# Pair cosines moved into the interaction stage, split attention outputs, and a rewritten measuring stage in a five-stage complex attention kernel

**Trace summary.** One profiled execution on the slowest core, in us unless ns is written; L12 is line 12 of the kernel. 1 busy time (PEld: TensorE's weight loads), 2 busy tenths in 40 slices (PEclk: granted clock), 3 DMA queues, 4 the chain that ended last, 5 costly groups with the idle time before them and its releaser, 6 DMA issues. The chain is left out here.

```text
span 1650.8 us, 27522 instructions
## 1 busy us (share of the span) xinstructions
PE 1412.6 (86%) x10097; PEld 1304.6 (79%) x10097; DVE 1026.9 (62%) x1671; ACT 800.6 (48%) x1295; POOL 244.4 (15%) x91
## 2 busy tenths in 40 slices
PE   6899979989989989965999999999994357777775
PEld 5799969989989989965988988888883246666664
DVE  5600167888788788773433433434424999999974
ACT  4323366675666666544433433424322855565522
POOL 2400032332233223232200200200000000000002
PEclk9999999999999999987999999999997577778887
DMA  6233210111111130004322423414124311110011
GB/s 217 86 117 123 105 64 36 64 64 51 64 64 51 64 114 38 38 26 128 107 73 72 131 54 87 117 51 102 52 83 142 113 50 53 62 63 28 6 58 51
DMA packets 56944, 126.57 MB, mean 77 GB/s; under 512 B 4864, under 2 KB 27712, under 8 KB 54720
## 3 DMA queue, kind: packets, MB, share of 16 engines
q1 hardware_dynamic: 54720, 117.55, 21.9%
q0 software_dynamic: 2176, 8.39, 1.4%
HBM read 75.07 MB, written 50.86 MB: 76 GB/s over the span
## 5 line engine op out<-in xcount | busy, mean ns | idle before, releaser
L67 PE MATMUL bank<-hT_hi,fold_hi 128*128 x768 | 220.9, 288 | 8.5 <-DVE fold_lo L861 5.7
L68 PE MATMUL bank<-hT_lo,fold_hi 128*128 x768 | 218.0, 284 | 0.0
L69 PE MATMUL bank<-hT_hi,fold_lo 128*128 x768 | 218.0, 284 | 0.0
L67 PE MATMUL bank<-out_hi,woT_hi 128*128 128x256 f32 x512 | 150.2, 293 | 11.7 <-DVE out_lo L1155 7.5
L67 PEld LDWEIGHTS bank<-hT_hi,fold_hi 128*128 128x128 f32 x768 | 148.1, 193 | 12.3 <-issue 6.4
L67 PE MATMUL bank<-intT_hi,attn_hi 128*128 128x512 f32 x384 | 151.1, 393 | 7.2 <-DVE attn_lo L1163 6.3
L68 PE MATMUL bank<-intT_lo,attn_hi 128*128 128x512 f32 x384 | 150.5, 392 | 0.0
L69 PE MATMUL bank<-intT_hi,attn_lo 128*128 128x512 f32 x384 | 150.2, 391 | 0.0
L68 PEld LDWEIGHTS bank<-hT_lo,fold_hi 128*128 128x128 f32 x768 | 148.2, 193 | 0.0
L69 PEld LDWEIGHTS bank<-hT_hi,fold_lo 128*128 128x128 f32 x768 | 148.1, 193 | 0.0
L68 PE MATMUL bank<-out_lo,woT_hi 128*128 128x256 f32 x512 | 146.0, 285 | 0.0
(11 more groups left out here) (227 smaller groups left out, 3759.6 us busy)
## 6 DMA issues: line engine op xcount, KB each, us to landing
attended<-oT SPq DMA_DIRECT2D x17, 1024.0 KB, 3.9
out_in<-attended SPq DMA_DIRECT2D x64, 256.0 KB, 6.9
states<-z_out SPq DMA_DIRECT2D x16, 1024.0 KB, 4.7
folded_weights<-fold_out SPq DMA_DIRECT2D x32, 384.0 KB, 2.3
carry<-folded_weights SPq DMA_DIRECT2D x32, 384.0 KB, 4.9
z_in<-states SPq DMA_DIRECT2D x5, 2048.0 KB, 8.0
carry<-states SPq DMA_DIRECT2D x3, 2048.0 KB, 8.7
int_rows<-in_L_rec_int_Wr POOLq DMA_DIRECT2D x4, 1024.0 KB, 5.8
```

The costliest lines, as they stand in the source:

```text
L67: nc.tensor.matmul(out, lh, rh, start=first, stop=False)
L68: nc.tensor.matmul(out, lh, rl, start=False, stop=False)
L69: return nc.tensor.matmul(out, ll, rh, start=False, stop=last)
```

**Old kernel.**

| | before |
|---|---|
| median of 3 runs | 1652.84 us (1651.5 to 1653.5) |
| profiled execution, its own time | 1652.45 us |
| its span in the profile | 1650.8 us |
| PE busy | 1412.6 us (86%) |
| DVE busy | 1026.9 us (62%) |
| ACT busy | 800.6 us (48%) |
| POOL busy | 244.4 us (15%) |
| DMA packets | 56944, 126.57 MB, mean 77 GB/s |

**Computes.**

```python
out_r = einsum('bhnm,bhmd->bhnd', w, vr)          # and out_i with vi
attn_r = out_r @ Wo_r.T + bo_r                    # and attn_i
R = einsum('bnd,ned->bne', attn_r, int_Wr) - einsum('bnd,ned->bne', attn_i, int_Wi)
I = einsum('bnd,ned->bne', attn_r, int_Wi) + einsum('bnd,ned->bne', attn_i, int_Wr)
phase = arctan2(Ii * Rj - Ri * Ij, Ri * Rj + Ii * Ij)
f = cos(phase) * strength[..., None]
sup_r = einsum('bijd,bjd->bd', f, R)              # and sup_i with I
norm = sqrt(sum(sup_r ** 2 + sup_i ** 2, axis=-1, keepdims=True) + 1e-08)
mr = sup_r / norm @ meas_Mr.T - sup_i / norm @ meas_Mi.T
mi = sup_r / norm @ meas_Mi.T + sup_i / norm @ meas_Mr.T
amp = sqrt(mr ** 2 + mi ** 2)
out = gelu(layernorm(amp @ post_W.T + post_b, post_g, post_be))
```

**Modification.**

- Attend: the outputs are split into high and low halves before they are stored, so that twice the bytes are written; the interact stage loads the halves, through GpSimd's queue, and splits nothing.
- Interact: z is stored with its squared magnitude as a third part. From the second state on, each tile of z is paired with the same tile of earlier states, loaded back from DRAM: 36 of the 48 cosines (6 pairs by 8 tiles) are computed here and stored in DRAM. The loops are unrolled. The sums of weight rows move from GpSimd to VectorE, and the weight rows of the last stage and its first tile are loaded ahead.
- Measure: 12 late cosines are computed (pair (2, 3) of each tile, and pair (1, 3) of tiles 4 to 7), and the others are loaded. The root of a magnitude product comes from Ln and Exp with one Newton step. The amplitudes of a tile are turned behind the superposition of the next one, and the layer norm of a tile is done inside the loop over the tiles.

The core of the diff. The functions with the same names in the two stages belong to the stage in which they stand; products, cosines, gains and the loop over the tiles at the end are VectorE's, and the loop with supT_hi is ScalarE's:

```diff
+        oT_ = sb("oT_split", [P, 2, HC, N, TQ], F32R)
...
-                wait_apart(sp, freed["dve"], done(j_t - 1, it, "dve"))
-                sp.dma_start(o_dram[bass.ds(it, 1)].rearrange("a p h n t -> (a p) (h n t)"),
-                             oT[:].rearrange("p h n t -> p (h n t)")).then_inc(s_out, 16)
+                wait_apart(sp, s_split, it + 2)
+                sp.dma_start(f32(o_dram[bass.ds(it, 1)]).rearrange("a p s h n t -> (a p) (s h n t)"),
+                             f32(oT_[:]).rearrange("p s h n t -> p (s h n t)")).then_inc(s_out, 16)
...
+            def outputs_hi(it, moved):
+                act.wait_ge(freed["dve"], moved)
+                act.wait_ge(s_out, (it + 1) * 16)
+                nc.scalar.activation(oT_[:, 0], oT[:], ACT.Identity).then_inc(s_ohi, 1)
             def low_products(it, fill, jobs):
-                act.wait_ge(s_out, (it + 1) * 16)
+                act.wait_ge(s_split, it + 1)
...
+                outputs_hi(it, done(j_t - 1, it, "dve"))
...
+            def outputs_lo(it):
+                dve.wait_ge(s_ohi, it + 1)
+                nc.vector.tensor_tensor(oT_[:, 1], oT[:], f32(oT_[:, 0]), ALU.subtract).then_inc(s_split, 1)
...
+def paired_early(i, j, tile):
+    return j < N - 1 or i == 0 or (i == 1 and tile < TILES - 4)
...
+            def load_other(j):
+                s, k, b, i = JOBS[j]
+                at_least(sp, s_dot, j - 1)
+                at_least(sp, s_p, j - 1)
+                sp.wait_ge(s_st[k], 16 * (i * NQ + step_of(s)[1] + 1))
+                sp.dma_start(other[:, j % 2], z_dram[i, rows_of(s, k)]).then_inc(s_other[j % 2], 16)
...
+            def store_z(s, k):
+                sp.wait_ge(s_m, TT * s + k + 1)
+                sp.dma_start(z_dram[step_of(s)[0], rows_of(s, k)], z[:, k]).then_inc(s_st[k], 16)
...
+            def load_out(s):
+                n, q = step_of(s)
+                at_least(pool, s_af, n_a * s)
+                for x in range(2):
+                    for ri in range(RI):
+                        for hh in range(HC):
+                            src = o_view[q, :, ri * HD:(ri + 1) * HD, x, hh, n, :].rearrange("c p t -> p c t")
+                            pool.dma_start(o_[x][hh * HD:(hh + 1) * HD, ri], src).then_inc(s_oin, 16)
...
+            def product(s):
+                n, q = step_of(s)
+                pe.wait_ge(s_alo, 3 * (s + 1))
+                pe.wait_ge(s_tlo, turn_0(n + 1))
                 for t in range(TT):
-                    for i in range(3):
+                    at_least(pe, s_m, TT * (s - 1) + t + 1)
...
+            def squares(s, t):
+                act.wait_ge(s_z, 2 * (TT * s + t) + 2)
+                nc.scalar.activation(z[:, t, 2], z[:, t, 0], ACT.Square)
+                nc.scalar.activation(banks[ZB + 3 * t][:], z[:, t, 1], ACT.Square).then_inc(s_sq, 1)
...
+            def logs(s, k):
+                j0 = first_job(s, k)
+                for b, _ in enumerate(others(s, k)):
+                    act.wait_ge(s_p, j0 + b + 1)
+                    at_least(act, s_c, done_in_place(j0 + b))
+                    nc.scalar.activation(inv[:, b], prod[:, b], ACT.Ln, bias=tiny2[:]).then_inc(s_inv, 1)
+            def root_inverses(s, k):
+                for b, _ in enumerate(others(s, k)):
+                    act.wait_ge(s_inv, stepped(s, k, b, 0, 3))
+                    nc.scalar.activation(inv[:, b], inv[:, b], ACT.Exp, scale=-0.5).then_inc(s_inv, 1)
+            def inverse_squares(s, k):
+                j0 = first_job(s, k)
+                for b, _ in enumerate(others(s, k)):
+                    act.wait_ge(s_inv, stepped(s, k, b, 1, 3))
+                    at_least(act, s_cst[b], 16 * earlier_in_place(j0 + b))
+                    nc.scalar.activation(cos[:, b], inv[:, b], ACT.Square).then_inc(s_inv, 1)
...
+            def dot_products(s, k, b):
+                j = first_job(s, k) + b
+                dve.wait_ge(s_other[j % 2], 16 * (j // 2 + 1))
+                dve.wait_ge(s_z, 2 * (TT * s + k) + 2)
+                at_least(dve, s_c, done_in_place(j))
+                nc.vector.tensor_tensor(dots[b][:], z[:, k, 0:RI], other[:, j % 2, 0:RI], ALU.mult).then_inc(s_dot, 1)
+            def mag2_products(s, k, b):
+                j = first_job(s, k) + b
+                dve.wait_ge(s_other[j % 2], 16 * (j // 2 + 1))
+                dve.wait_ge(s_m, TT * s + k + 1)
+                at_least(dve, s_c, done_in_place(j))
+                nc.vector.tensor_tensor(prod[:, b], z[:, k, 2], other[:, j % 2, 2], ALU.mult).then_inc(s_p, 1)
...
+            def cosines(s, k):
+                j0, b_n = first_job(s, k), len(others(s, k))
+                for b in range(b_n):
+                    dve.wait_ge(s_inv, stepped(s, k, b, 2, 3))
+                    nc.vector.scalar_tensor_tensor(out=cos[:, b], in0=prod[:, b], scalar=TINY * TINY, in1=cos[:, b],
+                                                   op0=ALU.add, op1=ALU.mult).then_inc(s_newt, 1)
+                for b in range(b_n):
+                    dve.wait_ge(s_newt, stepped(s, k, b, 0, 2))
+                    nc.vector.scalar_tensor_tensor(out=inv[:, b], in0=cos[:, b], scalar=3.0, in1=inv[:, b],
+                                                   op0=ALU.subtract, op1=ALU.mult).then_inc(s_newt, 1)
+                for b in range(b_n):
+                    dve.wait_ge(s_x, j0 + b + 1)
+                    dve.wait_ge(s_newt, stepped(s, k, b, 1, 2))
+                    nc.vector.tensor_tensor(cos[:, b], dots[b][:, 0], inv[:, b], ALU.mult).then_inc(s_c, 1)
...
+            for s in range(STEPS + 2):
+                n, q = step_of(s)
+                turning = s < STEPS and q == 1
+                if 2 <= s:
+                    state(s - 2, 1)
+                if 1 <= s <= STEPS:
+                    attn_lo(s - 1, 0)
+                if 2 <= s:
+                    mag2(s - 2, 1)
+                if turning:
+                    turns_lo(n, range(3))
+                if 2 <= s:
+                    cosines(s - 2, 0)
+                if turning:
+                    int_sums(n)
+                    turns_lo(n, range(3, 6))
+                if 1 <= s <= STEPS:
+                    attn_lo(s - 1, 1)
+                    attn_lo(s - 1, 2)
+                if turning:
+                    turns_lo(n, range(6, 9))
+                if 2 <= s:
+                    products(s - 2, 1, False)
+                if turning:
+                    turns_lo(n, range(9, n_t))
+                if s < STEPS:
+                    attn_sum(s)
+                if s < STEPS and q == 0:
+                    int_differences(n)
+                if 2 <= s:
+                    cosines(s - 2, 1)
+                if 1 <= s <= STEPS:
+                    state(s - 1, 0)
+                    products(s - 1, 0, True)
...
+    LATE = [[p for p, (i, j) in enumerate(PAIRS) if not paired_early(i, j, t)] for t in range(TILES)]
...
+            def load_cosines(t):
+                at_least(sp, s_g, len(NEXT) * t)
+                for p in range(NPAIR):
+                    if p not in LATE[t]:
+                        sp.dma_start(cos[:, p], cos_dram[p, t * P:(t + 1) * P]).then_inc(s_cosin, 16)
...
+            for t in range(1, TILES):
                 superpose(t)
+                turn_amp(t - 1)
+                norm(t)
                 last_layer(t - 1)
                 measure(t)
...
+            def gains(t):
+                act.wait_ge(s_cosin, 16 * early_0(t + 1))
+                at_least(act, s_gz, RI * t)
+                for j in range(N):
+                    i = FIRST[j]
+                    nc.scalar.activation(gain[:, j], cos[:, of(i, j)], ACT.Identity, bias=st[:, t, j, j:j + 1],
+                                         scale=st_half[:, t, i, j:j + 1]).then_inc(s_g0, 1)
...
+            for t in range(TILES):
+                supT_hi(t)
+                if t:
+                    ampT_hi(t - 1)
+                negate(t)
+                if t + 2 < TILES:
+                    inverses(t + 2)
+                if t + 2 < TILES:
+                    gains(t + 2)
+                if t == TILES - 1:
+                    for u in range(NEAR):
+                        gelu(u)
+                amplitude_squares(t, 0)
+                norm(t)
+                if t:
+                    deviation(t - 1)
+                amplitude_squares(t, 1)
+                amplitude(t)
...
+            def products(t):
+                l0 = late_0(t)
+                dve.wait_ge(s_zin[t % 2], 16 * (t // 2 + 1))
+                if t:
+                    dve.wait_ge(s_mags, 16 * mags_0(t + 1))
+                else:
+                    dve.wait_ge(shared.s_mags0, 16 * 2)
+                for b, p in enumerate(LATE[t]):
+                    m_i, m_j = [mags[:, n] if t else prod[:, n - FIRST_LATE] for n in PAIRS[p]]
+                    nc.vector.tensor_tensor(prod[:, b], m_i, m_j, ALU.mult).then_inc(s_p, 1)
+                for b, p in enumerate(LATE[t]):
```

(181 more changed lines are left out.)

772 lines of the change are left out of this document (356 added, 416 removed).

**After the run.** Run time went down by 3.4%.

The kernel after the change takes 1596.25 us (median of 4 runs, 1592.47 to 1601.86) beside 1653.17 us of the kernel before (4 runs, 1651.5 to 1654.09). The ratio is 0.9658, with a 95% interval of 0.9644 to 0.9673: 3.4% faster. The profiled execution has a span of 1593.2 us.

A forecast was written before the change was run, and what follows sets the result against it. The prediction took PE to limit the interact stage and DVE the measure stage. From 1653 us it took 115 us of measure-stage gain and added 50 us given back, for 1588 us, between 1545 and 1640.

The forecast's parts named there:

- VectorE set the pace before, about 40 us a tile: Measure stage before the change: DVE busy 39.6 of 40 us, so the 8 tiles cost some 40 us each.
- The stage would shrink from 405 to 290 us, a gain of 115 us: From the interact stage's last product to the end: 220 us for 8 tiles, 25 ahead, 25 behind, 20 to drain.
- 50 us given back: Part of the gain lost before the measure stage: 35 us over the interact stage, 10 us for loads, 5 us in attend.
- After the change VectorE would still set the pace, with 22 to 27 us of work a tile: Measure stage: DVE work of 22 us a tile with one late pair, 27 us with two; 8 tiles in about 220 us.
- its waits for ScalarE's high halves: Measure stage after the change: 3 us in which DVE waits for ScalarE's next high halves, added to its work.
- The cosines and the low halves beside the products would cost 35 us: Interact stage: 4 cosines add 19 us of DVE to a 29 us step, less 2.3 us of splitting; 35 us overall.
- The larger loads would cost 10 us: Interact stage: loads of 2 MB a step with 15 us to land, where 1 MB took 6.9 us; 10 us more.
- Attend would cost 5 us: Attend stage: it gets 2.3 us of DVE a step, 5 us in all.
- The strongest way to be slower, loads that stretch each step by 8 us: Interact stage: contention stretches all 16 steps, giving back 128 us instead of 45, ending near 1671 us; chance of slower 0.10.

**Why the prediction was right, and where its steps missed.**

**The outcome and its cause.** The kernel became 57 us faster (1596.25 us; forecast 1588, between 1545 and 1640 us). The main cause is the measure stage, from the last product of the interact stage to the end: 390 us before and 269 us after. In it VectorE was busy 279 of 292 us over the 8 tiles, and is now busy 155 of 195 us, as three quarters of the cosines are computed earlier, beside TensorE's products. From the first to the last superposition, where 96.7 us were gained, two things make up the gain, about half each. With TensorE turning the amplitudes of a tile right behind that tile again, and all else as changed, this stretch took 243.4 us: 48.0 less than before, by the work that left VectorE, and 48.7 more than in the changed kernel, by the order. That kernel took 1650.9 us, so without the new order the gain of the measure stage only just pays for what the interact side loses. The work alone was tested in the kernel before too: with nearly all of its pair arithmetic left out (16 of 512 columns) and its order kept, it took 1576 us instead of 1652 (one run), and the stretch 228.8 us. The 24.6 us gained before the first and after the last superposition were not taken apart by a run; in them the wait for the low halves of the measuring weights fell from 13.8 to 4.0 us.

**VectorE set the pace before, about 40 us a tile: right.** The superpositions of the first and the eighth tile start 283.2 us apart, 40.5 us a tile. The 144 matmul records that fell in the 40 us were read as one tile, which has 136 by the program; at that rate a tile would be 37.8 us, so the slip is small beside the 40.5 us measured.

**The stage would shrink from 405 to 290 us, a gain of 115 us: right in the difference, each end about 15 to 20 us off.** The last product was read off stretches of 50 us as ending near 1245 us; its records end at 1261 us, so that the stage was 390 us. After, it is 269 us, a gain of 121 us. In all, 115 us of gain and 50 us given back were forecast, and 121 and 64 us were measured. That the total is only 8 us off is in part luck: both terms were too small, and one shortens the time while the other lengthens it.

**After the change VectorE would still set the pace, with 22 to 27 us of work a tile: wrong engine, nearly right time.** VectorE has 155 us of work in 195 us, about 21 us a tile; its waits for ScalarE's high halves are 25.4 us in all, some 3 us a tile, as forecast. TensorE is busy 184 of 195 us, at a granted clock of 0.92. The distance between tiles is about 26.8 us ((194.7 - 7.3) / 7, with 7.3 us for a superposition), where 220 / 8 = 27.5 us was forecast. The prediction named neither the turn of the amplitudes nor the waits of TensorE for them (36.1 us before, 4.0 us after), and with that one move taken back the changed kernel is 54.6 us slower. So the right time for the tiles was reached without the step on which half of the gain between the first and the last superposition hangs.

**The cosines and the low halves beside the products would cost 35 us: right in size.** With the pair arithmetic of the interact stage on 16 of 512 columns the kernel took 1563.7 us, 32.6 us less. But 9.7 us of it are waits for loads that went with the arithmetic, though no transfer was changed, so the cost is not only that of late halves.

**The larger loads would cost 10 us: too small.** With 16 columns of each low half loaded it took 1572.9 us, 23 us less, and with small reloads of the earlier states 1578.4 us, 18 us less. The stretch of the interact stage grew by 50 us. With all three cuts it took 1539.6 us, and the stretch was 490.6 us, beside 495.7 us before: late loads and the crowding of VectorE and ScalarE make up all of the loss, and the two overlap. The term went by 6.9 us for 1 MB. That was the median of single pieces of 256 KB, four to a step, at a DMA share of 0.25. In the changed kernel the share from 1100 to 1200 us is 1.02, and pieces of the same size, in the part from 1020 us on, take 4.2 to 22.7 us to land, 9.8 in the median.

**Attend would cost 5 us: its own part is 1.3 us, but the way out of it was left out of the sum.** The first attention matmul comes 13.4 us later. The last attend matmul ends 1.3 us later; the other 12 us are the store of 2 MB and the first load of 2 MB, which nothing hides. From the issue of the store to that of the load it is 7.2 us instead of 4.2. The load is issued at 760.4 us, and the matmul that needs it starts at 778.3 us, 17.9 us later; at the second step the same load took 12.8 us. Two loads of 1 MB of interaction weights are issued beside the first one, at 759.9 and 760.4 us; no run shows what they cost it.

**The strongest way to be slower, loads that stretch each step by 8 us:** it came in part. Beside the first two steps, TensorE waited five times for loads in the interact stage, 25.4 us in all, where 16 times 8 us was named; with the three cuts together none of these five waits is left.

**What to carry to other kernels.**

Moving work off the engine that sets the pace pays only as far as the next engine's own waits are hidden. When VectorE's work of about 39 us a tile had become about 21, the place of one TensorE step behind a short chain of squares, sum and root decided over 54.6 us, as the sum stood last in VectorE's order for the tile. So look, for each engine's wait, at where in the other engine's order the awaited step stands, and put other TensorE work before the consumer. And price what goes to DRAM and back against the traffic that will be there after the change: a load that may start only when a buffer is free has a window (here the products, 16 us), and what counts is the landing time in the crowd.

**What the runs showed of the hardware.**

In the changed kernel the 8 loads of the second step, 2 MB in pieces of 256 KB, took 12.8 us from the first issue at 791.8 us until TensorE's wait for the last one ended, at 804.6 us, before any reload or store of the stage. That is 2.1 MB / 12.8 us = 164 GB/s. GpSimd took 4.9 us to issue the eight. The Trainium skill (DMA: Bandwidth & Descriptors, Bandwidth) gives 6.15 us of DMA time for a load of 1 MB issued from GpSimd; twice that is an estimate of 12.3 us, and the trace agrees. The rate that the same section sets beside it, 341 GB/s, is twice what these loads reached; the measurement decides.

One wait of TensorE cost more than its length. Behind the 7.6 us wait before the last step's products in the changed kernel:

```profile
1305.68 0.79 PE L67 MATMUL bank<-intT_hi,attn_hi 128*128 128x512 f32 x1 [7.64 <-DVE attn_lo L1295]
1306.27 0.63 PE L68 MATMUL bank<-intT_lo,attn_hi 128*128 128x512 f32 x1
1306.70 0.63 PE L69 MATMUL bank<-intT_hi,attn_lo 128*128 128x512 f32 x1
...
1310.84 0.40 PE L67 MATMUL bank<-intT_hi,attn_hi 128*128 128x512 f32 x1
1311.07 0.40 PE L68 MATMUL bank<-intT_lo,attn_hi 128*128 128x512 f32 x1
```

The starts of 512-column matmuls are 0.43 us apart at first and 0.23 us from 1310.84 us on, the two levels of 1.2 and 2.4 GHz. The granted clock is 1.00 in the 8 us up to 1298 us, 0.51 from 1305.7 to 1310.8 us and 1.00 again from there. The 12 matmuls from 1305.68 us take 5.2 us instead of 2.7. Between the superpositions the granted clock was 0.80 before and 0.92 after, and 0.85 with the turn of the amplitudes put back, so that part of the gain is the clock that fewer waits bring back. The Trainium skill (TensorE: Matmul & The Clock Gate, Part 1: The HAM clock gate) says that the clock follows how busy the array has been; the trace agrees, as TensorE was busy 212 of 292 us before and 184 of 195 us after.
